# A setup rebuilt: chunks between the steps of the self attention, paired distance tiles, fewer passes per chunk

**Profiler page.** One profiled execution on the slowest core, in us unless ns is written; L12 is line 12 of the kernel. 1 busy time (PEld: TensorE's weight loads), 2 busy tenths in 40 slices (PEclk: granted clock), 3 DMA queues, 4 the chain that ended last, 5 costly groups with the idle time before them and its releaser, 6 DMA issues.

```text
span 823.1 us, 36628 instructions
## 1 busy us (share of the span) xinstructions
PE 705.3 (86%) x15084; PEld 316.5 (38%) x15084; DVE 609.9 (74%) x1712; ACT 733.5 (89%) x650; POOL 170.7 (21%) x304
## 2 busy tenths in 40 slices
PE   6996679999999999998999898999999999989841
PEld 3444424443444344434443444334433443344321
DVE  3519756886888688858886888778877886788666
ACT  2436788999999999999999999999999999999741
POOL 2501511221222122212221222122211221122100
PEclk9999989999999999999999999999999999999975
DMA  3303521111111111111111111111111111111000
GB/s 106 83 22 115 169 86 48 44 41 41 43 38 37 43 46 36 37 44 44 40 35 42 45 40 35 41 45 41 35 40 46 41 35 40 41 36 35 5 1 25
DMA packets 36607, 38.36 MB, mean 47 GB/s; under 512 B 8430, under 2 KB 35088, under 8 KB 36512
## 3 DMA queue, kind: packets, MB, share of 16 engines
q1 hardware_dynamic: 35644, 36.59, 15.5%
q10 hardware_dynamic: 868, 0.48, 0.2%
HBM read 30.15 MB, written 6.42 MB: 44 GB/s over the span
## 4 chain that ended last, share of the span: by engine, by line
ACT 54%; issue 26%; PE 9%; DVE 4%; SPq 3%; DMA 1%; ACTq 1%; POOL 1%; POOLq 0%; DVEq 0%
ACT probs L714 53%; SPq L291 2%; PE ps L1224 2%; PE ps L1210 2%; PE ps L1325 1%; DMA k_parts_dram<-k_parts 1%; ACTq L727 1%; DMA q_parts_dram<-q_parts 1%; DVE stats L780 1%; POOL k_parts L545 1%; PE ps L1173 1%; DVE probs L1104 0%; PE ps L1152 0%; SPq L312 0%; ACTq L712 0%
## 5 line engine op out<-in xcount | busy, mean ns | idle before, releaser
L714 ACT ACTIVATE probs<-ps 128x1536 f32<-128x1536 f32 (+1 forms) x536 | 669.5, 1393 | 6.4 <-PE ps L1295 6.4
L1325 PE MATMUL ps<-probs,v_op 64*9 64x512 f32 (+1 forms) x8256 | 524.7, 499 | 3.8 <-DMA k_op<-k_parts_dram 3.8
L1295 PE MATMUL ps<-q_op,k_op 59*32 59x512 bf16 x6432 | 335.4, 383 | 64.6 <-ACT probs L714 61.7
L1295 PEld LDWEIGHTS ps<-q_op,k_op 59*32 59x32 bf16 x6432 | 103.6, 90 | 349.7 <-issue 258.7
L964 DVE TENSOR_SCALAR e_t<-ps 128x256 f32<-128x256 f32 x240 | 90.7, 419 | 146.9 <-PE ps L1295 146.9
L1325 PEld LDWEIGHTS ps<-probs,v_op 64*9 64x9 f32 x8256 | 172.4, 87 | 66.6 <-issue 10.1
L592 POOL TENSOR_SCALAR e_pow<-e_t 128x512 int32<-128x512 int16 x120 | 74.4, 620 | 356.4 <-DVE e_t L964 356.4
L585 POOL COPY v_op<-v_all 128x108 f32<-128x108 f32 x136 | 64.3, 473 | 175.1 <-PE ps L1325 174.4
L992 DVE SCALAR_TENSOR_TENSOR e_f<-e_f,e_pow 128x256 f32<-128x256 f32 x240 | 98.6, 449 | 0.0
L986 DVE SCALAR_TENSOR_TENSOR e_f<-e_u,e_f 128x256 f32<-128x256 f32 x240 | 90.4, 418 | 0.0
L981 DVE SCALAR_TENSOR_TENSOR e_u<-e_f 128x256 f32<-128x256 f32 x240 | 90.2, 417 | 0.2
(11 more groups left out here) (179 smaller groups left out, 262.8 us busy)
## 6 DMA issues: line engine op xcount, KB each, us to landing
k_op<-k_parts_dram SPq DMA_DIRECT2D x544, 36.0 KB
k_parts_dram<-k_parts SPq DMA_DIRECT2D x17, 288.0 KB, 3.1
k_op<-k_parts_dram SPq DMA_DIRECT2D x272, 12.0 KB
ctx_nat<-in_ctx_dram SPq DMA_DIRECT2D x16, 192.0 KB, 2.9
q_op<-q_parts_dram SPq DMA_DIRECT2D x32, 48.0 KB
q_parts_dram<-q_parts SPq DMA_DIRECT2D x2, 384.0 KB, 4.3
x_nat<-in_x_dram SPq DMA_DIRECT2D x1, 512.0 KB, 3.7
o_t<-att_rows SPq DMA_DIRECT2D x28, 16.0 KB
```

The costliest lines, as they stand in the source:

```text
L714: act.activation(probs[:, b % NP].rearrange("p u t -> p (u t)")[:, 0:columns], ps[:, bank:bank + BU, :].rearrange("p u t -> p (u t)")[:, 0 ...
L1295: return pe.matmul(ps[a:a + P // G, bank, :], k_op[W2 * r:W2 * r + KR, kslot, i, P * j + a:P * j + a + P // G], q_op[W2 * r:W2 * r + KR, q ...
L1325: last = pe.matmul(ps[32 * k:32 * k + DH + 1, ACC[h], a:b], v_op[W2 * h:W2 * h + W2, slot, j, (DH + 1) * k:(DH + 1) * (k + 1)], probs[W2 * ...
```

**Old kernel.**

| what | before |
|---|---|
| time, median of 3 (lowest to highest) | 824.02 us (822.88 to 824.13) |
| time of the profiled execution | 824.79 us |
| its span in the profile | 823.1 us |
| busy: PE, DVE, ACT, POOL | 86%, 74%, 89%, 21% |
| exponentials of the main loop, L714 | 536, 669.5 us busy |
| a chunk's three pieces on TensorE in the chain of waits (keys L1173, values L1176, turn L1164) | 0.84, 0.67, 0.33 us |
| end of the query projection (L1248) in the chain of waits | 70.98 us from the start |
| key subtraction on GpSimd, L545 | 17, 1027 ns each |

**Task.**

```python
# self attention; x: 1024x128, U: 128x32
y = x @ U; n = sum(y * y, -1)
attn = softmax(-(n[:, None] + n[None, :] - 2 * y @ y.T)); x = layernorm(x + attn @ x)
# cross attention; ctx: 6404x128
q, k, v = x @ Wq + bq, ctx @ Wk + bk, ctx @ Wv + bv   # 16 heads of 8
x = layernorm(x + (softmax(q @ k.T / sqrt(8)) @ v) @ Wo + bo)
# feed forward, 352 wide, activations and weights rounded to 8 bits
x = layernorm(x + ffn(x))
```

**Patch.** The self attention's y is laid out four times over the partitions, so that the two 512-column halves of a distance tile use rows 0 to 63 and 64 to 127, one matmul each; norms enter through squares instead of an own row. A chunk (keys, values, next turn) is processed between the distances and the product of each of the eight steps. A chunk's first key part is written from PSUM directly, without a float32 copy; the second goes from ScalarE to GpSimd; bv is folded into bo. Layer norm and queries are handled in halves. All chunk loops are unrolled, and keys of chunks 0 to 3 are loaded into k_op during the setup. The query halves are stored one by one. The main loop and the tail are unchanged. The core of the diff:

```diff
-        n_sel = sb("n_sel", [R, R + 1])
+        y_rhs = sb("y_rhs", [P, HQ])
+        y_lhs = sb("y_lhs", [P, T])
         neg_n = sb("neg_n", [P, TQ])
         attn_den = sb("attn_den", [P, TQ])
...
+            for n in range(4, NC):
+                load_ctx(n)
+                if n >= 6:
+                    store_k(n - 6)
+                if TQ <= n < TQ + KS:
+                    c = n - TQ
+                    if c == 0:
+                        sp.wait_ge(consts_ready, 1)
+                    sp.wait_ge(k_parts_written[c], 16)
+                    load_k(sp, c, c, slice(0, 32), k_loaded[c])
+            for n in range(NC - 6, NC - 3):
+                store_k(n)
...
             sp.wait_ge(zero_shift_written, 16)
-            sp.wait_ge(q_parts_written, 32)
+            sp.wait_ge(q_parts_written[0], 16)
             load_q(sp, 0, 0, slice(0, 32), 0, q_loaded[0])
-            sp.wait_ge(scores_done, AHEAD)
-            for c in range(1, KS):
-                load_k(sp, c, c, slice(0, 32), k_loaded[c], k_parts_written[c], 16)
-            for c in range(NC - 4, NC):
-                store_k(c - c % 4, c % 4)
...
+            def lower_parts(n):
+                pool.wait_ge(k_r_ready, n + 1)
+                pool.tensor_copy(k_parts[:, n % 4, 1, :], kr[:, n % 4, :]).then_inc(k_mid_ready, 1)
+                pool.wait_ge(k_mid_ready, n + 1)
+                pool.tensor_tensor(k_parts[:, n % 4, 2, :], kr[:, n % 4, :], k_parts[:, n % 4, 1, :],
+                                   ALU.subtract).then_inc(k_parts_ready, 1)
+            lower_parts(0)
...
+            for n in range(2, NC - 2):
+                lower_parts(n)
+            pool.wait_ge(q_r_ready, 2)
+            pool.tensor_copy(q_parts[:, 1, 1, :], qr[:, 1, :]).then_inc(q_mid_ready, 1)
+            pool.wait_ge(q_mid_ready, 2)
+            pool.tensor_tensor(q_parts[:, 1, 2, :], qr[:, 1, :], q_parts[:, 1, 1, :], ALU.subtract
+                               ).then_inc(q_parts_ready[1], 1)
+            lower_parts(NC - 2)
+            lower_parts(NC - 1)
...
+            def first_part(n):
+                act.wait_ge(k_projected, n + 1)
+                if n == 0:
+                    act.wait_ge(bias_ready, 1)
+                if n >= 4:
+                    act.wait_ge(k_parts_written[n % 4], 16 * (n // 4))
+                    act.wait_ge(k_abs_ready, n - 3)
+                act.activation(k_parts[:, n % 4, 0, :], ps[:, k_bank(n), 0:CK], ACT.Identity,
+                               bias=bias_cols[:, 0:1]).then_inc(k_hi_ready, 1)
...
             for j in range(TQ):
                 act.wait_ge(dist_done, j + 1)
-                act.activation(attn_e[:, j, :], ps[:, 2 * (j % 2):2 * (j % 2) + 2, :], ACT.Exp,
+                act.activation(attn_e[:, j, :], ps[:, 0:2, :], ACT.Exp,
                                bias=neg_n[:, j:j + 1], scale=2.0,
                                accum_out=attn_den[:, j:j + 1]).then_inc(attn_e_ready, 1)
+                first_part(j)
+                if j % 2 == 0:
+                    copy_values(j)
+                turn_ctx(j + 1)
             act.wait_ge(ffn_w_loaded, FFN_LOADS)
-            act.activation(sig[:], clips[:], ACT.Exp, scale=-1.0).then_inc(act_setup, 1)
...
+            def second_part(n):
+                dve.wait_ge(k_hi_ready, n + 1)
+                if n >= 4:
+                    dve.wait_ge(k_parts_ready, n - 3)
+                dve.scalar_tensor_tensor(out=kr[:, n % 4, :], in0=ps[:, k_bank(n), 0:CK],
+                                         scalar=bias_cols[:, 0:1], in1=k_parts[:, n % 4, 0, :],
...
-            moments(dve).then_inc(dve_setup, 1)
-            dve.wait_ge(act_setup, ACT_STD1)
+            dve.wait_ge(attn_o_done, 1)
+            dve.tensor_copy(o_t[:, HQ:T], ps[:, 3, :]).then_inc(o_t_dve, 1)
+            second_part(8)
+            def residual(half):
+                dve.wait_ge(o_turned, half + 1)
+                for j in range(4 * half, 4 * half + 4):
+                    last = dve.scalar_tensor_tensor(out=res[:, j, :],
+                                                    in0=ps[:, 2 + half, P * (j % 4):P * (j % 4) + P],
+                                                    scalar=attn_rden[:, j:j + 1], in1=x_nat[:, j, :],
+                                                    op0=ALU.mult, op1=ALU.add)
+                last.then_inc(res_ready, 1)
+                dve.wait_ge(res_ready, half + 1)
+                return spread(dve, range(4 * half, 4 * half + 4))
+            residual(0)
+            second_part(9)
...
+            for half, ready in ((0, x_t_dve), (1, x_t_act)):
+                pe.wait_ge(ready, 1)
+                pe.matmul(ps[:, 2 + half, :], u_sb[:].rearrange("p a r -> p (a r)"),
+                          x_t[:, HQ * half:HQ * half + HQ], start=True, stop=True).then_inc(y_made, 1)
+            turn(0)
...
+            def distances(j):
+                if j == TQ // 2:
+                    pe.wait_ge(y_ready_dve, 2)
+                if j:
+                    pe.wait_ge(attn_e_ready, j)
+                for half in range(2):
+                    a = 2 * R * half
+                    last = pe.matmul(ps[:, half, :], y_lhs[a:a + 2 * R, P * j:P * j + P],
+                                     y_rhs[a:a + 2 * R, :], start=True, stop=True)
+                last.then_inc(dist_done, 1)
             def attend(j):
                 pe.wait_ge(attn_e_ready, j + 1)
+                if j == 0:
+                    pe.wait_ge(y_ready_dve, 2)
                 for b in range(2):
-                    last = pe.matmul(ps[:, 4 + b, :], x_nat[:, j, :], attn_e[:, j, HQ * b:HQ * b + HQ],
+                    last = pe.matmul(ps[:, 2 + b, :], x_nat[:, j, :], attn_e[:, j, HQ * b:HQ * b + HQ],
                                      start=(j == 0), stop=(j == TQ - 1), skip_group_check=True)
                 if j == TQ - 1:
                     last.then_inc(attn_o_done, 1)
-            pe.wait_ge(dve_setup, V_NORMS)
...
+                distances(j)
+                if j == 0:
+                    pe.wait_ge(bias_ready, 1)
+                project_keys(j)
+                if j == 0:
+                    pe.wait_ge(neg_n_ready, 1)
+                project_values(j)
+                turn(j + 1)
+                attend(j)
...
+            for n in range(9, 13):
+                project_keys(n)
+                project_values(n)
+                turn(n + 1)
+            for half, ready in ((0, x1_dve), (1, x1_act)):
...
+            for half, ready in ((0, x1_dve), (1, x1_act)):
+                pe.wait_ge(ready, 1)
+                for j in range(4 * half, 4 * half + 4):
+                    last = pe.transpose(ps[:, 2 + half, P * (j % 4):P * (j % 4) + P], x1[:, j, :], ident[:])
+                last.then_inc(x1_turned, 1)
+            project_keys(13)
...
```

More of the change, by code:

```diff
@@ L114, in decoder_layer @@
         ones_row = sb("ones_row", [1, P])
-        two = sb("two", [P, 1])
+        minus_sel = sb("minus_sel", [P, 1])
         eps_col = sb("eps_col", [P, 1])
@@ L274, in e_low, with turn_bank, k_bank, v_bank @@
             return ap.bitcast(mybir.dt.int16).rearrange("p (t w) -> p t w", w=2)[:, :, 0]
+        def turn_bank(n):
+            return 4 if n <= TQ or n % 2 == 0 else 0
+        def k_bank(n):
+            return 5 if n <= TQ or n % 2 == 0 else 1
+        def v_bank(n):
+            return 6 if n <= TQ or n % 2 == 0 else 7
+        def before(n):
+            return n - 1 if n <= TQ else n - 2
+        def wait_values_copied(engine, n):
+            if n % 2:
+                engine.wait_ge(v_ready_dve, n // 2 + 1)
+            else:
+                engine.wait_ge(v_ready_act, n // 2 + 1)
         block = stack.enter_context(nc.Block())
@@ L521, in _ @@
             chain.step(pool.memset(ident[:], 0.0))
[L522 to L527, removed]
+            pool.affine_select(out=ident[:], in_=ident[:], compare_op=ALU.not_equal, fill=1.0, base=0,
+                               pattern=[[-1, P]], channel_multiplier=1).then_inc(ident_ready, 1)
@@ L542, in third_part @@
[L542 to L548, removed]
+            chain.step(pool.memset(last_rows[:], 1.0))
+            pool.wait_ge(w_loaded, W_LOADS)
+            for w, turned in ((wk_sb, wk_turned), (bias_rows, bias_turned)):
+                for r in range(R2):
+                    to = turned[:].rearrange("p (g r d i) -> p g r d i", g=NG, r=R2, i=G2)[:, :, r]
+                    of = w[:].rearrange("p (g i r d) -> p g r d i", g=NG, r=R2, i=G2)[:, :, r]
+                    pool.tensor_copy(to, of).then_inc(w_turned, 1)
@@ L550, in _ @@
+            chain.step(pool.tensor_scalar(wq_sb[:], wq_sb[:], QSCALE, None, ALU.mult))
+            for r in range(R2):
+                pool.tensor_copy(
+                    wq_turned[:].rearrange("p (g r d i) -> p g r d i", g=NG, r=R2, i=G2)[:, :, r],
+                    wq_sb[:].rearrange("p (g i r d) -> p g r d i", g=NG, r=R2, i=G2)[:, :, r]
+                    ).then_inc(w_turned, 1)
```

(221 more changed lines are left out.)

496 lines of the change are left out of this document (197 added, 299 removed).

**After the run.** Change in run time: -2.8%.

The changed kernel takes 801.19 us (median of 4 runs, 801.02 to 802.64); the kernel before took 824.08 beside it. The ratio is 0.9722, 95% interval 0.9704 to 0.9741: 22.9 us less. Spans of the profiled executions: 823.1 before, 800.9 after.

The account below looks back on a forecast made before the run. ScalarE's exponentials bound the untouched steady loop, so only its start and the stall behind it could move. Starting the loop 15.5 us earlier plus 3.5 us less stall made 19 us: 805 us, between 797 and 813.

Parts of the forecast that it names:

- What bounds the setup up to the end of the self attention: Setup before the main loop: TensorE runs the eight attention steps with almost no idle time, up to 56.55 us before the change.
- The step: Self attention: paired distance tile 1.0 us, chunk 1.84, product 1.91, so 4.75 us a step and 38 us for eight.
- The times up to the query store: Setup: first distances at 12.5 us, attention ends near 51 with nine chunks done, first query half at 71 us.
- The interleaving as such: Self attention: a chunk of 1.84 us of TensorE work goes into each of the eight steps.
- from the query store to the first exponential: End of setup: 12.7 us as before, from 71 to 83.7 us, then two more, giving 85.7.
- the flag and the last chunks: End of setup: overflow flag and chunks 14 to 16 add two us before the main loop's first exponential.
- The stall behind the start: Just behind the main loop's start: early key chunks and fewer outstanding stores remove 3.5 of 4.55 us of ScalarE stall.
- The way to the other side: Setup: GpSimd's two passes and longer queues make steps 7 us, loop starts about 104, kernel 827 us; chance of slower 0.02.

**Why the prediction was right.**

It said 805 us, between 797 and 813, faster; measured were 801.2. Point by point:

- **What bounds the setup up to the end of the self attention.** It was argued that TensorE does, back to back. Shown: in the changed kernel TensorE is busy for 40.48 of the 40.48 us of the eight steps, and a kernel with only the pairing undone (both halves of a distance tile on the same rows of the array) took 809.7 us against 801.2, with a first exponential 7.7 us later. Eight times 0.85 us of TensorE's work make 6.8, and the first tile, at half clock, adds some more: TensorE's work there counts in full.
- **The step.** Forecast were 1.0 us for a paired distance tile and 4.75 us for a step with its chunk; measured are 1.06 and 4.62. The forecast came from the value matmuls of the main loop, which put tiles on both row halves and on four column groups as well. Sixteen of their passes take 1.06 us; at the 0.48 us of a distance pass before the change they would take 1.9 if only the four column groups overlapped, so the row halves overlap too, and the inference was sound. The step came out 0.13 us shorter than forecast, as its product took 1.72 us in place of 1.91 and the pair 0.06 us more. The Trainium skill, TensorE: Matmul & The Clock Gate, section The mechanism (packing small matmuls), says that matmuls on different row groups of the array overlap; the trace agrees, 1.06 us paired and 1.91 not.
- **The times up to the query store.** First distances at 12.5 (11.3), end of the attention at 51 (51.7), query store at 71 us (70.2): within 1.2 us. The first of these hides an error: the first step took 7.8 us, not 4.75, since TensorE's granted clock was 0.57 of full from 11 to 19 us. That the end came out within a microsecond is in part luck: the start 1.2 us earlier than forecast and seven steps shorter by 0.13 us each offset 2.1 of the 3.1 us lost.
- **The interleaving as such.** The prediction counted it only through TensorE's work. A kernel with the eight chunks ahead of the steps and all else of the change kept took 806.9 us: TensorE was then busy for only 14.69 of the 19 us of the chunks, which waited for GpSimd's fills of the operand buffers (2.61 and 1.74 us) and a key store (3.80 us). So spreading the chunks hides the slow work of others. Of the 5.9 us, 4.3 are, by the profile, TensorE's idle time in the chunks; most of the rest is the product of each step, 1.91 us without a chunk ahead of it and 1.72 with one.
- **The term that was mis-sized: from the query store to the first exponential.** It was put at 12.7 us as before, plus two for the flag and the last chunks, 14.7 in all; it took 82.06 - 70.17 = 11.9. The 12.7 us were the part that was too large. Before, both query halves were stored before the first load; these are rows of its timeline:

```profile
88.45 1.07 SPq L449 DMA_DIRECT2D q_parts_dram<-q_parts  x2
...
93.61 1.99 SPq L312 DMA_DIRECT2D q_op<-q_parts_dram  x3
...
100.03 1.48 PE L1295 MATMUL ps<-q_op,k_op 59*32 59x512 bf16 x24 [1.91 <-DMA q_op<-shift_dram]
```

From the first store's issue to the first query load it took 93.61 - 88.45 = 5.2 us; with one half it took 72.79 - 70.17 = 2.6. Nor was this round trip the last thing awaited: the chain of waits goes through chunks 15 and 16 to the flag, ready at 79.0 us, and then 1.7 us of issue, to the first scores at 80.9. Before, the first scores came 1.6 us behind the last query issue. In the changed kernel that issue ended at 77.6 us, which gives 79.2 for the queries, as an estimate. So the flag and the last chunks cost some 1.7 us beyond them, near the two that were forecast. The whole term makes 2.8 us of the 3.8 by which the forecast was high, and the shorter round trip 2.5 of these.
- **The stall behind the start.** Forecast was 3.5 us less, found 3.1 (721.9 to 718.8 us from the first exponential to the end). Its reason was only half right: with the 18 loads of key chunks 1 to 3 put back behind the queries the kernel took 802.0 us, 0.7 more, and that profile lost 1.5 us behind the start. What the rest is was not isolated. TensorE's granted clock is no likely reason: over the first 15.1 us from the first scores it was lower in the changed kernel, 0.59 against 0.69.
- **The way to the other side**, GpSimd's second pass and longer queues stretching each step to 7 us: GpSimd is busy for 16.14 of 40.48 us in the steps, and each of its eight pairs of passes (0.50 + 0.91 us) waits for VectorE, 23.7 us in all. A kernel with one saved ScalarE pass put back in every chunk took 802.6 us: in the steps, where TensorE sets the pace, the pass did not show, and behind them its profile took 2.2 us more to the first exponential.

**The main cause of the measured outcome:** the main loop starts 19.1 us earlier (82.06 in place of 101.18 us), since up to the end of the self attention the changed kernel is bound by TensorE, and the change cuts both TensorE's work there and its idle time between the chunks: that end comes at 51.7 us in place of 56.5, with eight chunks done and not four, so that fewer are left between it and the loop. With pairing and interleaving both undone, and all else of the change kept, the kernel took 818.2 us (ratio 0.9913), so these two are 15.7 of the 22.9 us: pairing 8.3 alone, interleaving 5.9 alone. Both act ahead of the end of the attention: with both undone it came at 71.1 us in place of 51.7, and the stretch from there to the first exponential was 30.3 us in either kernel. Not all of the 15.7 us is TensorE's work and idle time, though. The kernel with both undone ran at a lower granted clock in every execution (mean 0.958 to 0.964, against 0.967 to 0.969 for the changed kernel). In its profile, 3.7 us above its median, a stretch at half clock cost 9.3 us; in the changed kernel's profile, 1.4 us above its median, it cost 3.1. As an estimate, if the distance to the median is all clock, that leaves 5.6 against 1.7 us in the medians, so some 4 of the 15.7 us, and the share of the two themselves may be nearer 12. What calls that stretch forth was not found.

The remaining 7.2 us, or up to some 11 by that estimate, belong to the rest of the change: the shorter way to the distances, halves in layer norm and queries, fewer passes and early keys. Some 3 of them lie behind the first exponential, as this stretch took 718.7 us with both undone, 718.8 in the changed kernel and 721.9 before. Three parts were tested: 1.8 us for one pass of ScalarE per chunk and 0.7 for the early keys, neither clearly above its uncertainty, and nothing for the matmuls of zeros at the start. How the others share the rest stays open.

**What to carry to other kernels.**

Where a stage is bound by TensorE and a contraction needs half the array's rows or fewer, lay the operand out on both row halves and let two matmuls run at once: here this brought eight tiles from 1.91 to 1.06 us at the price of a few small copies. Try dealing independent work out between the steps of a dependent chain in place of stacking it ahead of it: here that was worth 5.9 us, and the larger part of it was TensorE's idle time behind the fills, stores and copies of other engines. And before pricing what follows, look which of several conditions of the next stage comes last; a round trip that looks critical may be beside the path.

**What the runs showed of the hardware.**

TensorE's granted clock fell in the middle of dense work. The windows of the changed kernel, busy us by stretch:

```profile
0.00:11.00 11.00, 7.97 (x36) 4.02 (x37) 5.76 (x14) 3.55 (x5) 3.75 (x20) 1.00 0.74 221
11.00:19.00 8.00, 8.00 (x27) 4.64 (x25) 2.58 (x6) 2.77 (x5) 3.23 (x4) 0.57 0.13 39
```

It had been busy for 7.97 of 11 us, with no gap over 1.3 us once the first matmul had run, and was busy all through the 8 us in which it was granted 0.57 of full, that is for the most part 1.2 GHz in place of 2.4. This cost the first step some 3 us (7.8 in place of 4.62). Of the five variants that start with the same zero matmuls one showed 0.59 in the same stretch and four 0.79, and the one without them 0.79 too, so that the length differs between executions; what sets it off was not found. With the chunks ahead of the steps the clock fell a second time as the steps began (0.62 from 31 to 37 us), and without the pairing too it was 0.50 from 31 to 50 us, in both after 19 us in which TensorE was busy for 14.69 and 15.52. The kernel before shows 1.00 from 11 to 19 us, and no such stretch before 78 us.

The recorded clock is not to be trusted in the first microseconds: before the change it reads 1.00 up to 11 us, yet a pass of 512 columns in the projection of x lasted 1060 ns, and four of them took 3.6 us; behind the zero matmuls the four take 1.95. The Trainium skill, TensorE: Matmul & The Clock Gate, section Seeing it yourself, says that trace events of the clock gate have been seen to be unreliable; this agrees. The faster start did not change the kernel's time: without the zero matmuls its ratio to the kernel before was 0.9722, as with them.
